# A softmax step split in two on VectorE: row maxima apart from reciprocals and weights, in a windowed-attention stage

**Profiler page.** The page is one execution under the profiler, slowest core; times in us unless marked ns, Lnnn a source line. Parts: engine busy times, 40 slices in busy tenths (PEclk is TensorE's granted clock), DMA queues, the critical chain, the costliest instruction groups (busy, mean ns, idle before and its releaser), DMA issues. The chain is left out here.

```text
span 2553.8 us, 45980 instructions
## 1 busy us (share of the span) xinstructions
PE 2060.4 (81%) x17234; PEld 1349.0 (53%) x17337; DVE 1710.5 (67%) x3403; ACT 1198.9 (47%) x2235; POOL 857.0 (34%) x673
## 2 busy tenths in 40 slices
PE   5886579986589994777798989877887887787877
PEld 3555157873479983443244444444555544555544
DVE  5875977768956665666677777737777435777553
ACT  2232866646333332322255555546665434666442
POOL 1110034331056661012276768553221223221141
PEclk8986789999689997888899999988999998998999
DMA  4211034451351113332322322011000001000000
GB/s 147 56 48 44 1 92 131 141 167 50 132 219 51 49 46 113 89 84 84 85 76 73 90 77 69 24 51 61 1 1 1 25 1 52 1 1 1 34 9 25
DMA packets 107467, 159.65 MB, mean 63 GB/s; under 512 B 26064, under 2 KB 85236, under 8 KB 104180
## 3 DMA queue, kind: packets, MB, share of 16 engines
q1 hardware_dynamic: 102836, 144.64, 18.5%
q0 software_dynamic: 4416, 12.06, 1.6%
HBM read 109.42 MB, written 47.19 MB: 61 GB/s over the span
## 5 line engine op out<-in xcount | busy, mean ns | idle before, releaser
L3016 DVE TENSOR_REDUCE xa_max<-psum 128x1 f32<-128x1024 f32 (+1 forms) x256 | 246.3, 987 | 94.0 <-PE psum L2927 89.3
L3099 ACT ACTIVATE xa_work<-psum 128x1024 f32<-128x1024 f32 (+1 forms) x208 | 212.9, 1025 | 185.8 <-PE psum L2950 174.4
L3156 POOL TENSOR_TENSOR xa_ctx_f<-xa_ctx_f,xa_work 128x1024 f32<-128x1024 f32 x96 | 226.9, 2364 | 44.2 <-ACT xa_work L3099 36.8
L3333 PE MATMUL psum<-xa_c_parts,x_hl_f 128*128 128x512 bf16 x536 | 138.7, 403 | 62.0 <-ACT qk_raw_l L3543 20.6
L2927 PE MATMUL psum<-xa_key_rows,xa_query_rows 96*128 96x512 bf16 (+1 forms) x512 | 131.9, 350 | 29.1 <-DVE xa_max L3016 15.4
L2967 PE MATMUL psum<-xa_work,xa_values 128*32 128x128 f32 (+1 forms) x3328 | 141.1, 287 | 0.0
L1087 POOL TENSOR_TENSOR text_q<-text_q 128x512 bf16<-128x512 f32 x64 | 81.1, 1270 | 177.0 <-ACT text_q L1505 176.6
L2950 PE MATMUL psum<-xa_query_rows,xa_key_rows 98*128 98x512 bf16 (+1 forms) x416 | 130.4, 396 | 11.2 <-DVE xa_max L3016 11.2
L3580 ACT ACTIVATE w_p_l<-psum,w_max_l 128x256 f32<-128x256 f32 (+1 forms) x256 | 110.6, 459 | 56.4 <-DVE w_max_l L3482 56.4
L1837 PE MATMUL psum<-moe_rows,moe_w 128*128 128x256 bf16 x1104 | 130.3, 276 | 4.9 <-issue 4.9
L2096 ACT CAST x_ch<-moe_raw 128x512 bf16<-128x512 f32 x92 | 56.9, 618 | 158.9 <-DVE moe_raw L2011 149.7
(11 more groups left out here) (484 smaller groups left out, 5015.4 us busy)
## 6 DMA issues: line engine op xcount, KB each, us to landing
text_q<-in_moe_w SPq DMA_DIRECT2D x64, 256.0 KB, 3.5
experts<-text_q SPq DMA_DIRECT2D x64, 256.0 KB, 2.8
moe_w<-experts SPq DMA_DIRECT2D x16, 1024.0 KB, 8.9
xa_key_rows<-cross_keys SPq DMA_DIRECT2D x48, 200.1 KB, 3.4
ctx_chunk<-in_ctxT SPq DMA_DIRECT2D x24, 300.0 KB, 3.0
cross_keys<-xa_k_hl SPq DMA_DIRECT2D x6, 800.5 KB, 3.7
moe_w<-pairs_out SPq DMA_DIRECT2D x8, 512.0 KB, 7.5
xa_ctx_f<-in_ctxT SPq DMA_DIRECT2D x4, 800.5 KB, 5.1
```

The source lines that it names most:

```text
L3016: v.tensor_reduce(t["maxes"][n % 2][:, qt * HU + a, part:part + 1], u.wide[:, 0:c1 - c0], AX.X, ALU.max).then_inc(*u.free)
L3099: act.activation(t["exps"][k % EXPS][0:rows], u.wide[0:rows].rearrange("p (m q) -> p m q", q=T), ACT.Exp, scale=1.0 / float(np.sqrt(np.flo ...
L3156: g.tensor_tensor(total, other, exps, ALU.add).then_inc(*s.added.up())
L3333: ins = pe.matmul(b.ap, x[:, i, h, w * P:(w + 1) * P], t["wqkv"][:, j, h, cols], start=(h, n) == (0, 0), stop=(h, n) == (1, 2))
```

**Old kernel.**

| | before |
|---|---|
| median of three runs | 2553.82 us (2547.07 to 2555.61) |
| the profiled execution's own time | 2555.11 us, span 2553.8 us |
| granted TensorE clock, mean over the span | 0.903 |
| busy: TensorE, VectorE, ScalarE, GpSimd | 81%, 67%, 47%, 34% of the span |
| 1800 to 1850 us (first layer's attention): TensorE, VectorE, ScalarE | 40.1, 35.3, 32.5 us of 50 |
| 2200 to 2250 us (second layer's attention): TensorE, VectorE, ScalarE | 37.9, 39.1, 32.8 us of 50 |

**Reference program.**

```python
h = shift_token(x)
q, k, v = jnp.split(h @ wqkv, 3, axis=-1)            # 256 -> 3 x 512
q = l2norm(q) * q_scale
k = l2norm(k) * k_scale
q, k = rotary_xpos(q, k)
# every window of 128 queries looks at its own 128 keys and the 128 before
sim = einsum('bhwid,bhwjd->bhwij', 8 * q, look_around(k))
attn = softmax(where(mask, -big, sim), axis=-1)
x = x + (attn @ look_around(v)) @ wo
# then the gated feed-forward network
```

**Modification.** The plan's step "softmax" becomes two: "peak", in its old place, and "weigh", after the combine step of the tile before it. VectorE takes the maxima in "peak" and the reciprocals and weights in "weigh"; ScalarE makes all its exponentials in "peak", as a single run. The list that `mingle` spreads the other units' steps over has six entries a tile where it had five, so that these steps fall elsewhere between them, on every engine. For a unit in the middle, with the other units' steps in parentheses (a projection is P and tile, part; project 01 and 11 are those with a sum of squares), the order was

```diff
--- before.py
+++ after.py
@@ -3191,7 +3191,7 @@
                 before, after = GATED_FIRST[0:1], GATED_FIRST[1:2]
             elif n == LAST_W:
                 before = GATED_FIRST[2:3]
-            main += [("score", u, w)] + tail[0:1] + before + [("softmax", u, w)] + after + tail[1:2] + last
+            main += [("score", u, w)] + tail[0:1] + before + [("peak", u, w)] + after + tail[1:2] + [("weigh", u, w)] + last
             last, tail = tail[2:], [("flip", u, w), ("combine", u, w), ("output", u, w)]
         rotations = rotate(u + 1) if u + 1 < UNITS_W else []
         projections = project(u + 2) if u + 2 < UNITS_W else []
@@ -3467,10 +3467,10 @@
             v.wait_ge(*s.added(n + 1))
             v.wait_ge(*s.inverted(u + 1))
             v.tensor_tensor(heads3(tn[:]), heads3(tn[:]), norm, ALU.mult).then_inc(*s.rotated.up())
-        elif kind == "softmax":
+        elif kind == "peak":
             w, = step[2:]
             n, lo = WU * u + w, alone(u, w) * P
-            peak, total, p = t["peak"][n % 2], t["total"][n % 2], t["p"][n % 2]
+            peak = t["peak"][n % 2]
             scores = m.psum[:, 0:4, :].rearrange("p b (x j) -> p (b x) j", x=2)[:, :, lo:2 * P]
             for x in range(2):
                 h = slice(4 * x, 4 * x + 4)
@@ -3482,6 +3482,10 @@
                 v.tensor_scalar(peak[:, h], peak[:, h], -8.0, None, ALU.mult).then_inc(*s.peaks.up())
             if n >= LAST_W - 2:
                 ffn_dve(m, fs, f, use, GATED_FIRST[n - LAST_W + 2:n - LAST_W + 3], layer)
+        elif kind == "weigh":
+            w, = step[2:]
+            n, lo = WU * u + w, alone(u, w) * P
+            total, p = t["total"][n % 2], t["p"][n % 2]
             for x in range(2):
                 h = slice(4 * x, 4 * x + 4)
                 v.wait_ge(*use["score", u, w, x].done)
```

**Outcome.** Run time went up by 0.97%.

The change makes the kernel slower: 2573.33 us (median of five runs, 2571.06 to 2581.52) against 2552.71 us (median of five as well, 2547.07 to 2555.61), a ratio of 1.0097 with a 95% interval of 1.0079 to 1.0116. That is 20.6 us. The profiled execution has a span of 2571.6 us (2553.8 before) and the same 45980 instructions; the mean granted TensorE clock is 0.901 (0.903 before).

What follows compares the result with a forecast made beforehand. In attention no engine is full; VectorE, ScalarE and TensorE wait in turn. About 2.1 us a unit in six of eight units, two layers, +25 us, less 4 in the last units, was put at +20: 2573 us, range 2556 to 2590.

Steps and rivals of the forecast that it cites:

- The gap in front of the sum: Attention, VectorE: ScalarE sets 4.3 us from exponentials to sum of squares; 1.4 us of rotation left in first tile, nothing in second.
- the first tile's net loss: First tile of a unit: maxima start earlier, but 2.7 us of weights come behind the sum; net +1.5 us.
- the maxima gained more than was thought: First tile: the rotation no longer stands ahead of the maxima, so they and all behind start some 1.1 us earlier.
- the second tile's late weights: Second tile: weights land in VectorE's wait before the inverse norms, which ScalarE ends, so they cost little.
- The queries' copy: Second tile: ScalarE's 0.58 us copy follows the exponentials, delaying the projections' copies and TensorE's work after them, +0.6 us.
- The last units: Last two units of each layer: no squares in the way, so about 2 us a layer given back, 4 in all.
- The number of units: About 2.1 us a unit lost in six of eight units of each of two layers: +25 us.
- The way to the other side: Rotation and earlier maxima fill 15 us of waits a layer, late weights hidden behind TensorE's: about 2530 us; faster had 0.10.

**Why the prediction came out at the right time, and which of its steps missed.**

The kernel was forecast at 2573 us, 20 us more than before, and took 2573.33 us, 20.6 us more (ratio 1.0097, 1.0079 to 1.0116). The kind of the loss was seen rightly. That the number met to within 1 us is luck: several terms were off, and their errors cancel.

**The main cause.** Two steps came to stand behind the wrong neighbour on an engine that works through its steps in order.

First, VectorE's weights (the softmax's reciprocals and scalings) now stand behind the sum of squares of the next projections, and the sum waits for a square that ScalarE makes only after its eight exponentials. VectorE does not pass the waiting sum: in one unit it stood from 1850.9 to 1853.8 us, although ScalarE had ended the exponentials and their sums at 1852.1 us, and half of them by 1850.3 us. VectorE waits 44.8 us for squares in the first layer's attention, where it waited 3.9 us. With the weights moved ahead of the sum and nothing else touched, the kernel took 2555.84 us beside 2549.5 us for the old one, so 6.3 us are left of the loss.

Second, ScalarE's copy of the queries out of PSUM now stands behind the exponentials, and TensorE stands until the bank is empty: 27.4 us in one layer at the transposes of the rotated queries and keys, where it was 6.4 us. (Its waits at the projections behind the same exponentials, 20.3 us before, are gone; all its waits together grew from 52.1 to 53.0 us in 250 us. How the copy's price parts into the later place of this wait and the lower clock behind it was not tried by itself.) With this step alone put ahead of the exponentials the kernel took 2555.99 us beside 2552.85 us: 3.1 us are left.

With both put right, the kernel took 2540.20 us, 12.7 us less than the old one. The two are worth 18.5 and 18.9 us by marks on VectorE's timeline (from the first inverse norms to the last residual addition of each layer), 35.4 us together, where the change had lost 22.8 us. So with both corrections the two layers take 12.6 us less than before the change (526.8 us against 539.4). Of this gain, 5.8 us lie in the second to sixth units, where the copy is only put back; 1.9 us lie in the first units and 4.9 us in the last two, where the correction moves the copy ahead of its old place in the first and the seventh unit, and there it was not tried how much the copy gives.

**The gap in front of the sum: right in kind, its price too large.** The prediction said that ScalarE sets the time from the exponentials to the sum of squares, that the change leaves 1.4 us of rotation in it in the first tile and nothing in the second, and that the first tile loses 1.5 us net. The time from the first exponential to the sum is 5.5 us before (1848.59 to 1854.06) and after (1848.33 to 1853.80), and VectorE stands for 2.90 us in it and for 4.65 us in the second tile. But the first tile's net loss was not 1.5 us. From the inverse norms to the second tile's maxima, a middle unit (the second to the sixth of each layer, ten in all) took 19.07 us before and 19.98 after the change, so the first tile loses 0.9 us. With VectorE's order alone changed, these ten units took 341.6 us where they had taken 326.8, 1.5 us each, but of this 1.0 us lies in the first part and 0.5 us in the second. Part of the difference is that the maxima gained more than was thought (1.4 us ahead in the unit looked at, where 1.1 was said; see below). That the second tile's late weights cost little was right: with the queries' copy put back, the second part takes 13.85 us with late weights and 13.82 us with early ones. That the idle time is the cause, and not how late the weights come for TensorE, is shown by a kernel in which they stay behind the sum and a scaling and a rotation fill the first tile's gap: 2558.93 us beside 2549.5 us, so half of the loss is gone (18.8 of 22.8 us by the marks), as much as with early weights.

**The queries' copy: near in a middle unit, too small in sum.** It was put at 0.6 us a unit, 7 us in all. Between the changed kernel and the one with the copy put back, the ten middle units differ by 7.2 us, 0.7 each. But 2.1 us more lie in the first unit of each layer and 9.6 us in the last two, and for the last two the prediction had no such term. The second part of a middle unit, where the copy stands, lost 1.0 us (13.61 to 14.64) where 0.6 was forecast, and 0.9 us with only the order of the other engines changed. In the seventh unit the copy fell behind not only the exponentials but also ScalarE's root of the coming feed-forward network with the two table loads around it. TensorE's timeline there before the change:

```profile
1961.56 3.70 PE L3398 MATMUL psum<-wo_l,w_oc_l 128*128 128x256 f32 x8 [6.06 <-ACT w_q_l L3568]
```

and after it, with ScalarE's rows:

```profile
1966.77 1.28 ACT L3806 ACT_TABLE_LOAD   x1
...
1968.06 0.30 ACT L3806 ACTIVATE ln_std<-ln_mean_var,eps 128x4 f32<-128x4 f32 x1
1968.38 1.28 ACT L230 ACT_TABLE_LOAD   x1
...
1969.78 0.57 ACT L3572 COPY w_q_l<-psum 128x512 f32<-128x512 f32 x1
...
1970.49 3.75 PE L3398 MATMUL psum<-wo_l,w_oc_l 128*128 128x256 f32 x8 [8.07 <-ACT w_q_l L3572]
```

Part of the 18.9 us is thus more than an undone loss, as the correction moves the copy ahead of where it had been in this unit and in the first.

**The last units: wrong.** The prediction let them give back 4 us, since no squares stand in the way there. They cost 3.8 us more (126.7 against 122.9 us over both layers). With VectorE's order alone changed, the same stretch takes 119.5 us, 3.4 less than before: the gain that was forecast is there. With the other engines' order alone changed it takes 129.8 us, 6.9 more, and this hid the gain. The copy just shown is the step behind it: with the copy put ahead in the changed kernel, the stretch takes 117.1 us.

**The number of units: too high.** The 2.1 us a unit were counted twelve times, +25 us. The middle units lose 1.9 us (0.9 in the first tile, 1.0 in the second, where 1.5 and 0.6 were said), and there are ten of them, +19.4 us; the first unit of each layer loses nothing (89.3 against 89.7 us with the stretch ahead of it), and why is open. So the units' term was 6 us too high, and that of the last units 8 us too low. The two errors nearly cancel, which is why the forecast met the measured +20.6 us. (The forecast's own terms, 12 times 2.1 less 4, add up to +21 us and not +20; by the marks the loss is 22.8 us.)

**The way to the other side: it was half true.** It let the filled waits and earlier maxima bring the kernel to 2530 us. The earlier maxima are real: from the inverse norms to the first exponential of the next first tile it was 6.7 us (1841.85 to 1848.59) and is 5.3 us (1842.99 to 1848.33). With the two misplaced steps out of the way the kernel took 2540.20 us, 12.7 us less than the old one beside it.

**What to carry to other kernels.**

When a step is split so that other work can run between its parts, read from the other engine's order what that work itself waits for: work that waits behind the same run of exponentials fills no gap, it only pushes the ready work behind itself. A list whose entries are spread evenly moves every step of every engine when it grows by one entry; look for short copies that empty PSUM and now stand behind a long run, and look at the first and last rounds separately, since the spread falls otherwise there.

**What the runs showed of the hardware.**

A wait of TensorE can cost more than its length, by the clock. In the second tile of a unit in the middle of the first layer (near 1870 us), TensorE stood for 2.67 us before the change, and then made six 128x512 multiplications in 1.47 us; after the change it stood for 3.79 us at the transposes ahead of them, and the same six took 2.77 us. The stretches behind the two waits, first before and then after the change (columns: us, busy us and instructions of TensorE, its weight loads, VectorE, ScalarE, GpSimd, then the granted TensorE clock, DMA share and GB/s):

```profile
1867.90:1871.60 3.70, 3.45 (x16) 2.26 (x17) 2.10 (x5) 2.99 (x5) 0.00 (x0) 1.00 0.00 0
```

```profile
1870.10:1875.60 5.50, 5.46 (x21) 3.71 (x22) 3.70 (x12) 3.47 (x6) 0.00 (x0) 0.69 0.00 0
```

At 1.00 the engine has its full 2.4 GHz; 0.69 is a stretch that holds both levels, 1.2 and 2.4 GHz. The Trainium skill, "TensorE: Matmul & The Clock Gate", section "What's actually happening", has the idle array at 1.2 GHz and lets activity release the throttle. By that rule, the trace agrees: behind the 3.79 us of idle time the multiplications ran at the lower level. This is 1.3 us in this unit, and the prediction had no term for it.

The length of the wait does not settle it alone. In the kernel with the queries' copy put back, TensorE stood for 3.27 us ahead of these six multiplications in two units, and they took 1.47 us in one and 2.65 us in the other:

```profile
1801.99 1.47 PE L3337 MATMUL psum<-xa_c_parts,x_hl_f 128*128 128x512 bf16 x6 [3.27 <-ACT qk_raw_l L3551]
...
1868.29 2.65 PE L3337 MATMUL psum<-xa_c_parts,x_hl_f 128*128 128x512 bf16 x6 [3.27 <-ACT qk_raw_l L3551]
```

The loss is uneven for the same reason, as it seems. The five middle units of the first layer lost 2.7, 1.3, 2.7, 1.0 and 2.8 us. In the three that lost most, the second tile's projection took 1.47 us before and 2.17, 2.77 and 2.44 us after the change. In the two others it took 2.34 us before and after: TensorE had stood for 5.01 us ahead of it before the change, the clock was low then too, and these units had nothing left to lose there. Over these five units, before the change, after it and with both corrections:

```profile
1776.71:1939.21 162.50, 132.05 (x1007) 92.97 (x1020) 122.71 (x254) 104.38 (x277) 37.55 (x48) 0.96 0.00 1
```

```profile
1773.83:1946.82 172.99, 137.14 (x1007) 95.72 (x1022) 120.47 (x254) 104.67 (x277) 34.67 (x48) 0.93 0.00 1
```

```profile
1773.25:1932.32 159.07, 133.65 (x1019) 94.10 (x1032) 126.17 (x254) 104.64 (x277) 34.37 (x48) 0.96 0.00 1
```

TensorE is busy for 5.1 us more with the same work after the change, of the 10.5 us that these units take longer. Not all of it is lost time: with the weights alone moved ahead of the sum it is busy for 137.1 us too, and the five units take 164.9 us. What the clock costs by itself was not tried.

A change of ScalarE's tables took 1.28 us each way here, and the root started 0.01 us after the load had ended (1966.77 + 1.28 against 1968.06). The Trainium skill, "ScalarE: Activation LUTs", section "What ACT_TABLE_LOAD costs", gives about 1283 ns for the load and about 1380 ns more for a drain; the load agrees, but no such second part shows in this trace, and the measurement decides.

What stays open: the kernel with VectorE's order alone and the one with the queries' copy put back differ, beyond the place of the copy and of a few other steps in the first and seventh units, in whether the keys' first turn stands ahead of or behind the combine step. They took 18.9 and 3.1 us more than the old kernel measured beside them (13.4 and 3.9 us by the marks). How much of that lies in the order of turn and combine was not tried by itself. Nor was it tried how the gain of some 12.6 us with both corrections parts into the earlier maxima, that order, and the copy's new place in the first and seventh units.
